# A Mamba, attention and mixture-of-experts kernel: dt spread over partitions by transfers on ScalarE's queue, with the exponential in place, and three side changes

### Which function is being tuned?

```python
def step(h, inp):                                   # selective scan, 1024 steps, per batch
    dt_t, B_t, C_t, x_t = inp                       # dt: 128 channels; B, C: 16 states
    dA = jnp.exp(dt_t[..., None] * A)
    dBx = dt_t[..., None] * B_t[:, None, :] * x_t[..., None]
    h = dA * h + dBx
    return (h, jnp.einsum('bdn,bn->bd', h, C_t))
dt = jax.nn.softplus(dt_low @ W_dt + b_dt)
...
x = silu(_group_norm(mamba(x), gn_gamma, gn_beta)) + x
t = _to_tokens(x)
t = t + attention(_ln_t(t))                         # 8 heads of 8, causal, softmax
router_probs = jax.nn.softmax(x @ router_w + router_b, axis=-1)      # x = _ln_t(t)
top_p, top_i = jax.lax.top_k(router_probs, 2)
top_p = top_p / jnp.sum(top_p, axis=-1, keepdims=True)
expert_out = jnp.einsum('bnd,edc->bnec', x, expert_w) + expert_b
gathered = jnp.take_along_axis(expert_out, top_i[..., None], axis=2)
t = t + jnp.einsum('bnk,bnkc->bnc', top_p, gathered)
```

### What does the change do?

- dt is no longer split in bf16 parts and spread by TensorE. It is stored to DRAM once for each batch, and each chunk's 8 rows come back with a transfer that repeats them for 16 states, 512 KB into one of four buffers of `decay`. The first four are issued by SyncE, the other twelve by ScalarE, for the chunk two ahead of the exp just done, after a wait for the scan two behind. ScalarE takes the exp in place, 1024 tokens at once.
- The experts' columns lie with the expert innermost, turned once by GpSimd; the sum over experts reads contiguous values.
- V and the transposed maxima are copied out of PSUM by ScalarE, not VectorE.
- q,k: ScalarE copies the product to SBUF, and GpSimd, not VectorE, subtracts the high part.
- Units, folds, turns and side work stand at other rounds and steps.

```diff
         ident = sb("ident", [P, P])
         ident_bf = sb("ident_bf", [P, P], BF16)
         mask_q = sb("mask_q", [P, P], BF16)
@@ -125,14 +127,13 @@
         z_gate = sb("z_gate", [P, T])
         b_rep = sb("b_rep", [P, T])
         c_rep = sb("c_rep", [P, T])
-        dt_rows = sb("dt_rows", [P, NG, T], BF16)
         u_rows = sb("u_rows", [P, NG, T], BF16)
-        decay = sb("decay", [P, 2, T])
+        decay = sb("decay", [P, DECAYS, T])
...
-        part = [read[:, 4 + i // 2, (i % 2) * (T // 2):(i % 2 + 1) * (T // 2)].bitcast(BF16) for i in range(6)]
+        part = [read[:, 4 + i // 2, (i % 2) * (T // 2):(i % 2 + 1) * (T // 2)].bitcast(BF16) for i in range(3)]
         gn_stats = sb("gn_stats", [C, 2, 6])
         gn_mv = sb("gn_mv", [C, 2])
...
 
 
 
-        UNITS_IN = (4, 0, 2, 1, 1, 1, 2, 0, 2, 1, 2, 2, 0, 2, 1, 1, 0, 0, 1, 1, 2, 1, 2, 1, 0, 1, 0, 1)
-        FOLDS = ((0, 0, 12), (0, 1, 7), (1, 0, 20), (1, 1, 20))
-        TURNS = ((0, "attn_t", 0), (1, "attn_t", 1), (2, "proj", 0), (6, "xn_t", 0), (8, "xn_t", 1),
-                 (10, "router", 0), (13, "expert", 0), (15, "expert", 1), (16, "expert", 2), (16, "expert", 3),
+        UNITS_IN = (4, 0, 2, 1, 2, 0, 2, 0, 2, 1, 2, 2, 0, 1, 2, 0, 1, 0, 1, 1, 2, 1, 2, 1, 1, 1, 0, 0)
+        FOLDS = ((0, 0, 13), (0, 1, 8), (1, 0, 20), (1, 1, 20))
+        TURNS = ((0, "attn_t", 0), (1, "attn_t", 1), (2, "proj", 0), (10, "xn_t", 0), (10, "xn_t", 1),
+                 (11, "router", 0), (13, "expert", 0), (16, "expert", 1), (16, "expert", 2), (18, "expert", 3),
                  (19, "expert", 4), (20, "expert", 5), (23, "expert", 6), (23, "expert", 7), (26, "out_t", 0),
-                 (27, "out_t", 1))
-        VARIANCE_AT, SCALE_AT, GATES_AT = 3, 5, 12
+                 (26, "out_t", 1))
+        FIRST_SPREADS, SPREAD_LAG = 2, 2
+        VARIANCE_AT, SCALE_AT, GATES_AT = 3, 7, 12
         BEFORE = len(UNITS_IN) - NKEY
         assert sum(UNITS_IN) == UNITS
         ROUNDS = [(n - BEFORE if n >= BEFORE else None, list(range(sum(UNITS_IN[:n]), sum(UNITS_IN[:n + 1]))),
...
-        def less_high(engine, c, n):
-            engine.wait_ge(high_parts.sem, high_parts.at(c, n + 1))
-            engine.tensor_tensor(rest[:, n, :], (dt, u)[n], part[3 * n], ALU.subtract)\
-                .then_inc(rests.sem, 1)
-
-        def less_mid(engine, c, n):
-            engine.wait_ge(mid_parts.sem, mid_parts.at(c, n + 1))
-            engine.tensor_tensor(part[3 * n + 2], rest[:, n, :], part[3 * n + 1], ALU.subtract)\
-                .then_inc(low_parts.sem, 1)
+        def less_high(engine, c):
+            engine.wait_ge(high_part.sem, high_part.at(c, 1))
+            engine.tensor_tensor(rest, u, part[0], ALU.subtract).then_inc(u_rest.sem, 1)
+
+        def less_mid(engine, c):
+            engine.wait_ge(mid_part.sem, mid_part.at(c, 1))
+            engine.tensor_tensor(part[2], rest, part[1], ALU.subtract).then_inc(low_part.sem, 1)
+
+        def spread_dt(engine, c, k):
+
+            rows = dt_dram[c.number, CH * chunk(k)[2]:CH * (chunk(k)[2] + 1), :]
+            engine.dma_start(decay[:, k % DECAYS, :], rows.unsqueeze(0).to_broadcast([NS, CH, T]))\
+                  .then_inc(dt_in[k % DECAYS].sem, 16)
 
...
                           .then_inc(t1_back_in.sem, 16)
                     if c:
-
-                        for r, parts in enumerate((high_parts, mid_parts, low_parts)):
-                            for n, (rows, arrived) in enumerate(((dt_rows, dt_rows_in), (u_rows, u_rows_in))):
-                                sp.wait_ge(parts.sem, parts.at(c, n + 1))
-                                hold(sp, "sp")
-                                for g in range(NG):
-                                    sp.dma_start(rows[32 * r:32 * (r + 1), g, :],
-                                                 part[3 * n + r][GW * g:GW * (g + 1), :]).then_inc(arrived.sem, 16)
+                        sp.wait_ge(dt_ready.sem, dt_ready.at(c, 1))
+                        hold(sp, "sp")
+                        sp.dma_start(dt_dram[c.number, :, :], dt).then_inc(dt_stored.sem, 16)
+                        for r, part_ready in enumerate((high_part, mid_part, low_part)):
+                            sp.wait_ge(part_ready.sem, part_ready.at(c, 1))
+                            hold(sp, "sp")
+                            for g in range(NG):
+                                sp.dma_start(u_rows[32 * r:32 * (r + 1), g, :],
+                                             part[r][GW * g:GW * (g + 1), :]).then_inc(u_rows_in.sem, 16)
+                        sp.wait_ge(dt_stored.sem, dt_stored.at(c, 16))
+                        hold(sp, "sp")
+                        for k in range(FIRST_SPREADS):
+                            spread_dt(sp, c, k)
                     if p:
                         sp.wait_ge(t1_copied.sem, t1_copied.at(p, 1))
                         hold(sp, "sp")
...
+                    if c:
+                        for k in range(FIRST_SPREADS, DECAYS):
+                            spread_dt(sp, c, k)
                     if b:
                         sp.wait_ge(max_t_copied.sem, max_t_copied.at(b, 1))
...
 
+                    def qk_less_high():
+                        pool.wait_ge(qk_copied.sem, qk_copied.at(p, 1))
+                        pool.tensor_tensor(rest_qk, rest_qk, qk_part[0], ALU.subtract).then_inc(qk_rest.sem, 1)
+
...
+                pool.tensor_copy(w_expert[:, :, :], w_expert_in[:, :, :].rearrange("p e c -> p c e"))\
+                    .then_inc(experts_turned, 1)
                 pipeline(pool, program)
 
...
 
+                    def take_values():
+                        if not b.is_first:
+                            act.wait_ge(values_added.sem, values_added.at(b, 0))
+                        act.wait_ge(v_ps.sem, v_ps.at(b, 1))
+                        act.copy(v_aug[:, :, :, 0:DH], banks(0).rearrange("p (i h d) -> p i h d", h=H, d=DH))\
+                           .then_inc(v_copied.sem, 1)
+
...
-                        act.wait_ge(rests.sem, rests.at(c, n + 1))
-                        act.copy(part[3 * n + 1], rest[:, n, :]).then_inc(mid_parts.sem, 1)
+                    def high_u():
+                        act.wait_ge(u_ready.sem, u_ready.at(c, 1))
+                        act.copy(part[0], u).then_inc(high_part.sem, 1)
+
+                    def mid_u():
+                        act.wait_ge(u_rest.sem, u_rest.at(c, 1))
+                        act.copy(part[1], rest).then_inc(mid_part.sem, 1)
 
                     def high_qk():
                         act.wait_ge(qk_ps.sem, qk_ps.at(p, NH))
                         act.copy(qk_part[0], banks(2, 2)).then_inc(qk_high.sem, 1)
+                        act.copy(rest_qk, banks(2, 2)).then_inc(qk_copied.sem, 1)
 
                     def mid_qk():
                         act.wait_ge(qk_rest.sem, qk_rest.at(p, 1))
                         act.copy(qk_part[1], rest_qk).then_inc(qk_mid.sem, 1)
 
                     for batch, work in ((c, silu_argument), (c, gate_tanh), (c, softplus_start), (c, take_b),
-                                        (c, softplus_end), (p, group_norm), (c, take_c), (c, lambda: high(0)),
-                                        (c, lambda: high(1)), (c, lambda: mid(0)), (p, take_t1), (c, lambda: mid(1)),
-                                        (p, take_xn_t), (p, high_qk), (p, mid_qk)):
+                                        (c, softplus_end), (p, group_norm), (c, take_c), (c, high_u), (c, mid_u),
...
 
-                    def decay_unit(k2):
-
-                        k, h = k2 // 2, k2 % 2
-                        act.wait_ge(dt_rep.sem, dt_rep.at(c, k2 + 1))
-                        if k >= 2:
-                            act.wait_ge(scanned.sem, scanned.at(c, NH * (k - 1)))
-                        j = chunk(k)[2]
-                        act.activation(decay[:, k % 2, halves(h)], bank_of(("dt", k2)), ACT.Exp,
-                                       scale=a_scale[:, j:j + 1])\
-                           .then_inc(decayed.sem, 1)
+                    def decay_chunk(k):
+
+                        arrived, j = dt_in[k % DECAYS], chunk(k)[2]
+                        act.wait_ge(arrived.sem, arrived.at(c, 16 * (k // DECAYS + 1)))
+                        act.activation(decay[:, k % DECAYS, :], decay[:, k % DECAYS, :], ACT.Exp,
+                                       scale=a_scale[:, j:j + 1]).then_inc(decayed.sem, 1)
+                        if k >= SPREAD_LAG and k - SPREAD_LAG + DECAYS < NJ:
+                            act.wait_ge(scanned.sem, scanned.at(c, NH * (k - SPREAD_LAG + 1)))
...
 
+                    def take_max_t():
+                        act.wait_ge(max_t_ps.sem, max_t_ps.at(b, 1))
+                        act.copy(max_t[:, :], banks(ACC).bitcast(BF16)[0:3 * H, :]).then_inc(max_t_copied.sem, 1)
+
...
-                    if c:
-                        act.wait_ge(low_parts.sem, low_parts.at(c, 2))
-                    for s, units, turns in ROUNDS:
```

(86 more changed lines are left out.)

53 lines of the change are left out of this document (21 added, 32 removed).

### What does the profiler show before the change?

How to read it: one execution, slowest core, us unless ns; L and a number is a source line. 1 busy time by engine, 2 the same in 40 slices (tenths; PEclk the granted TensorE clock), 3 DMA queues, 4 the chain that set the end, 5 groups by cost and what they waited for, 6 DMA issues and landing times.

```text
span 1470.7 us, 17619 instructions
## 1 busy us (share of the span) xinstructions
PE 1120.9 (76%) x6288; PEld 461.6 (31%) x6388; DVE 1154.0 (78%) x1427; ACT 703.6 (48%) x1298; POOL 485.9 (33%) x260
## 2 busy tenths in 40 slices
PE   4266367769886898789877988689878877886994
PEld 1011102323342333333333334233333333432442
DVE  5594597897699888898898979988889889259235
ACT  2334332458444764276436654477437621660660
POOL 2162353534353333343254335243335321000000
PEclk9557557889987999799978998799979997899796
DMA  1200330211311112201330121101220121030000
GB/s 43 50 1 14 95 57 15 54 29 34 62 47 35 29 32 59 66 1 34 70 79 3 34 62 44 46 14 34 50 73 2 34 55 37 4 74 7 4 15 8
DMA packets 25966, 55.29 MB, mean 38 GB/s; under 512 B 8582, under 2 KB 8970, under 8 KB 23499
## 3 DMA queue, kind: packets, MB, share of 16 engines
q1 hardware_dynamic: 25878, 54.15, 16.2%
HBM read 28.54 MB, written 13.00 MB: 28 GB/s over the span
## 4 chain that ended last, share of the span: by engine, by line
PE 31%; DVE 25%; issue 15%; POOL 6%; ACT 6%; another core or an unknown queue 1%; DVEq 0%; POOLq 0%; ACTq 0%
DVE row_max L955 11%; POOL read L687 6%; DVE state L1029 5%; PE ps L1424 5%; PE ps L1291 5%; PE ps L1409 4%; PE ps L1183 4%; PE ps L1194 3%; PE ps L1340 3%; PE ps L1203 2%; ACT probs L830 2%; PE ps L1188 2%; DVE drive L1038 2%; PE ps L1393 1%; PE ps L1295 1%
## 5 line engine op out<-in xcount | busy, mean ns | idle before, releaser
L687 POOL TENSOR_TENSOR read<-state,c_rep 128x1024 f32<-128x1024 f32 x128 | 303.6, 2372 | 438.7 <-DVE state L1029 344.9
L830 ACT ACTIVATE probs<-ps 128x512 f32<-128x512 f32 (+3 forms) x768 | 326.9, 498 | 108.4 <-PE ps L1412 76.5
L955 DVE TENSOR_REDUCE row_max<-ps 128x1 f32<-128x640 f32 (+7 forms) x352 | 334.4, 988 | 54.9 <-PE ps L1295 52.4
L1291 PE MATMUL ps<-k_stack,q_stack 128*128 128x512 bf16 (+3 forms) x672 | 209.7, 391 | 77.2 <-DVE row_max L955 73.2
L791 ACT ACTIVATE decay<-ps,a_scale 128x512 f32<-128x512 f32 x256 | 177.4, 697 | 151.4 <-PE ps L1340 127.9
L1029 DVE TENSOR_TENSOR_SCAN state<-decay,drive 128x1024 f32<-128x1024 f32 x96 | 245.3, 2556 | 1.2 <-POOL read L687 1.0
L1409 PE MATMUL ps<-q_stack,k_stack 128*128 128x512 bf16 (+3 forms) x727 | 202.4, 345 | 25.6 <-DMA q_stack<-max_parts_dram 12.5
L1340 PE MATMUL ps<-dt_rows,pick 128*128 128x512 bf16 x229 | 106.5, 465 | 88.3 <-DVE state L1014 40.4
L1424 PE MATMUL ps<-probs,v_aug 128*32 128x512 f32 (+3 forms) x1536 | 167.8, 509 | 4.4 <-ACT acc_sb L819 1.7
L1038 DVE TENSOR_TENSOR drive<-ps,b_rep 128x512 f32<-128x512 f32 x192 | 130.0, 680 | 51.9 <-PE ps L1340 51.8
L1409 PEld LDWEIGHTS ps<-q_stack,k_stack 128*128 128x128 bf16 x768 | 76.3, 102 | 220.5 <-ACT probs L830 95.4
(11 more groups left out here) (185 smaller groups left out, 1370.4 us busy)
## 6 DMA issues: line engine op xcount, KB each, us to landing
q_stack<-q_parts_dram SPq DMA_DIRECT2D x48, 192.0 KB
k_stack<-k_parts_dram SPq DMA_DIRECT2D x48, 192.0 KB
dt_rows<-read SPq DMA_DIRECT2D x96, 64.0 KB, 2.0
u_rows<-read SPq DMA_DIRECT2D x96, 64.0 KB, 2.0
k_parts_dram<-read SPq DMA_DIRECT2D x40, 128.0 KB, 2.4
q_parts_dram<-read SPq DMA_DIRECT2D x24, 128.0 KB, 2.2
xs<-in_x SPq DMA_DIRECT2D x8, 256.0 KB, 3.6
residual<-in_x SPq DMA_DIRECT2D x8, 256.0 KB, 9.6
```

The lines of the kernel that those rows point to most:

```text
L687: pool.tensor_tensor(read[:, k % (2 * NG), :], state[:, k % 2, :], c_rep[:, :], ALU.mult)\
L830: act.activation(probs[:, e % (2 * QUAD), 0:w], bank_of(("scores", e))[:, 0:w], ACT.Exp, scale=SCALE).then_inc(exped.sem, 1)
L955: dve.tensor_reduce(row_max[:, i, h0:h0 + nh], scores[:, :, 0:P * (i + 1)], AX.X, ALU.max, negate=True).then_inc(row_maxed.sem, 1)
L1291: last = pe.matmul(ps[:, bank, 0:w], q_stack[:, h0 + hh, tokens(i)], k_stack[:, h0 + hh, h * BANK:h * BANK + w], start=True, stop=not diag ...
```

### How long did it take before?

| | |
|---|---|
| median of the runs | 1472.35 us |
| lowest and highest | 1471.16, 1510.57 us |
| the profiled execution, its own time | 1472.47 us |
| its span in the trace | 1470.7 us |
| PE busy | 1120.9 us (76%) |
| DVE (VectorE) busy | 1154.0 us (78%) |
| ACT (ScalarE) busy | 703.6 us (48%) |
| POOL (GpSimd) busy | 485.9 us (33%) |
| mean granted TensorE clock | 0.844 |

### What happened to the run time?

The edit saved 4.6% of the run time.

The kernel after took 1404.18 us (median; 1402.07 to 1405.26), the kernel before 1472.26 in the same runs: a ratio of 0.954, with a 95% interval of 0.9525 to 0.9555. The profiled execution has a span of 1403.4 us.

What follows compares the result with a forecast made beforehand. VectorE was taken to set the pace (busy 84.8 of 96 us in full stretches). Savings of 48 (six full stretches), 6 (scans alone) and 6 (last three) make 60, less 5: 1472 - 55 = 1417 us, range 1375 to 1460.

Steps and rivals of the forecast that it cites:

- the side changes: Each full stretch: contiguous expert sums save 3.1 us; moving V, maxima and q,k work off VectorE, about 2 us, counted 1.
- The dt products: Each full stretch: TensorE loses some 14 us of dt products; 4 us of VectorE's 7.8 us wait is counted saved.
- the row: Profile row for the 96 us of a full stretch: 7.8 us of VectorE's idle time ends on a TensorE product.
- 6 us of gain: Two stretches of scans alone and their fronts: 3 us saved each.
- The strongest way to the other side: Transfers of dt spreads, started two chunks ahead, come late: 1555 us; slower by over 2% given 0.12.
- the rival had taken 12: Ring of transfers: a 512 KB spread takes 12 us, so two chunks take 12 + 1.1 us, 6.5 each.
- What was taken off for risks: Whole kernel: 5 us off the 60 us saved, for a lower TensorE clock and late transfers.
- The last three calls: Three last stretches: 2 us saved each by the expert sums.
- the 0.3 of the forecast: ScalarE in a full stretch: 32 exps of 700 ns become 16 of about 1.1 us, 5 us less, none counted.

### Why the total was right and most of its parts were not

The forecast was 1417 us, and 1404 was measured, inside the range of 1375 to 1460. The sum came near by luck: a part that had been left out was larger than the parts that were too high. The main cause of the 68 us is the new order of the work, with 39.5 us when timed alone.

**The main cause was left out.** The forecast priced the new tables (which round and which step each unit, fold, turn and projection stands at) with nothing. With these tables alone the old kernel took 1432.0 us instead of 1471.5: 39.5 of the 68 us. Adding the side changes brought 1421.9 (10.1 us more), adding the spread of dt 1404.2 (17.7 us more). Beside the new spread, without the side changes, they were worth 34.3 us (1462.7 to 1428.4). The diff showed the tables as plainly as the rest, but a table has no row of its own; its price stood in the idle time. VectorE was idle for 19.5 us of a call of 160.5 us (62.6 - 54.4 in the front, 97.9 - 86.6 in the rounds), and with the tables alone for 15.1 us of 154.6. In the same two windows TensorE's granted clock rose from 0.84 to 0.91 and from 0.93 to 0.96; how much of the shorter waits is the order and how much the clock stays open. Which of the moved entries does it was not taken apart either, beyond this: old round tables in the new kernel cost 13.7 us, and with the new tables alone the six fronts gave 24.7 us and the six stretches of rounds 14.7, so both the rounds and the steps of the fronts count.

**The dt products: right size, wrong reason.** The forecast gave 4 us a full call to the spread, because TensorE would be free of 12 to 14 us of products. With all else new, the spread took the rounds of the six calls from 556.2 to 529.3 us, 4.5 a call. But for the most part it was not TensorE's time: a product of the same size put back for each unit, right ahead of the product of u, cost 3.6 us in the whole kernel, which is hardly clear of the noise. Given a bank of the five-bank ring as well, held until the exp was done, it cost 20.1 us more, and VectorE's waits for the spread u in one call's rounds went from 3.6 back to 7.9 us. The wait that the row put down to a product of TensorE was mostly a wait for a seat. The share of TensorE's time is bounded only in part: the extra products added 55.7 us to the line of the spreads, where the dt products had taken 106.5 in the kernel before. A row "waited for PE" names the last to finish, not what held PE up.

**The side changes: right only together with the spread.** The forecast was 4 us a call (3.1 for the sums and 1 for copies). With the spread in place, undoing them cost 24.2 us, the six calls going from 881.5 to 905.8, 4.0 each. Without the spread they gave 10.1 us, and 0.9 in each of the six calls (913.4 to 908.3): in one call's rounds VectorE was busy for 83.3 us instead of 86.0, but waited for the spread u for 7.7 us instead of 6.3, and the rounds took 94.9 us instead of 95.0. Each of the two changes took away a limit that hid the other: 17.7 us for the spread behind the side changes, 3.6 in front of them (1432.0 to 1428.4).

**The start lost where 6 us of gain were forecast.** The forecast took 3 us off each of the two stretches of scans alone with its front. The second stretch ended 6.7 us later instead. Its first scan had come 8.3 us earlier, and the scans of the first stretch took 61.6 us as before; the second stretch lost it all, with 78.0 us instead of 63.0. The strongest way to the other side had been named as a late ring of transfers, and it did happen, once: in the second of these stretches the spreads met the loads of the q and k stacks, three spreads landed in 15.5 us at the median instead of 4.7, and the scans waited 20.5 us, in five waits, for exps. With the stack loads put behind the twelfth chunk, the stretch took 63.3 us instead of 78.0 and the kernel 1393.7 us. In the full calls, with 5.7 us a chunk (90.5 us for 16), two chunks are longer than the 4.7 us of a landing (the rival had taken 12), and the exps waited for transfers for 4.7 us in the first call and 0.2 to 1.2 in the others: that the ring would pace the whole kernel was the step of that rival that did not come.

**What was taken off for risks** was 5 us, for a lower clock and for late transfers. The mean granted clock went up instead, from 0.844 to 0.856, and the late transfers alone cost more, as the 10.5 us show that came back with the stack loads later. Unpriced was what really gave time back: the 96 scans of the full calls took 265.3 us instead of 245.3 (48 instead of 30 took over 2.4 us). The last three calls gave 2.7 us where 6 were forecast; why was not looked into.

The scan's growth is a lock between VectorE and GpSimd. In a full call of the kernel after (start, length, then engine and line):
```profile
590.88 2.28 DVE L1045 TENSOR_TENSOR_SCAN state<-decay,drive 128x1024 f32<-128x1024 f32 x1
...
593.33 2.35 POOL L711 TENSOR_TENSOR read<-state,c_rep 128x1024 f32<-128x1024 f32 x1 [6.12 <-DVE state L1045]
...
594.25 3.57 DVE L1045 TENSOR_TENSOR_SCAN state<-decay,drive 128x1024 f32<-128x1024 f32 x1
...
597.91 2.35 POOL L711 TENSOR_TENSOR read<-state,c_rep 128x1024 f32<-128x1024 f32 x1 [2.23 <-DVE state L1045]
```
The first scan takes 2.28 us. The next begins at 594.25 while GpSimd's product runs until 595.68, and takes 3.57: the 1.43 us of overlap, and then 2.14. The row of the scans in a full call of before shows that it had been there already, less often:
```profile
L1029 DVE TENSOR_TENSOR_SCAN state<-decay,drive 128x1024 f32<-128x1024 f32 x16 | 40.6, 2536 | 0.2 <-POOL read L687 0.2
```
Of the 61 scans of before that met no product of GpSimd none took over 2.3 us, and the 35 that met one lost 26.3 us on 30.9 us of overlap; after, 49 lost 46.4 on 52.9, and nine more began in the last 0.05 us of a product and lost nothing. The loss grows as the scans wait less: they took 252.7 us with everything but the spread, and 265.3 with it; 251.3 with the extra product and its seat, and 260.6 without the seat. That more of them begin while GpSimd works because there are fewer waits between them fits this, but was not tested by itself. The Trainium skill, "SBUF — State Buffer", section "Who interferes with whom", says that a VectorE instruction with two SBUF inputs contends with a GpSimd instruction that reads SBUF, and that the order of issue decides which of the two blocks. The trace agrees: the later scan lost most of its overlap. It agrees in the other order too: five times a scan that had begun first kept its 2.28 us, and the GpSimd product that began under one of them, at 606.28, took 3.87 us instead of 2.35.

The same section says that transfers never contend with a compute engine. The trace agrees: the scans of halves, which read their drive from PSUM, took 1220 to 1221 and 1280 ns in both kernels, while the DMA share in the second stretch of scans alone rose from 0.27 to 0.62.

### What carries over to other kernels?

Where several engines share a ring of buffers, ask of each product how long it holds its buffer as well as how long it takes: here a product alone cost 3.6 us and its seat 20.1. Price a new order of the work by the idle time of the pacing engine, and time it alone before crediting the operations it came with; it was over half of this gain (39.5 of 68 us). Before a stream of transfers joins a stretch, look for what else loads there, since the same stretch with the other loads moved away took 63.3 us instead of 78.0, where it had 63.0 before the stream was there.

### What did the runs show beyond what was expected?

- The exp of 1024 values in place in SBUF took 1157 ns, against two halves from PSUM of 700 each: 0.24 us less, not the 0.3 of the forecast.
- An issue of a spread on ScalarE's queue took 0.52 to 0.61 us.
- With the extra products put back (without a seat) TensorE's mean granted clock rose from 0.856 to 0.881; what that gave back in the other matmuls was not measured.
